# A later transpose, a shorter normalisation at three places and another order of the vector work in a four-stage transformer kernel

**Profile.** How to read it: one execution, slowest core, us unless ns; L and a number is a source line. 1 busy time by engine, 2 the same in 40 slices (tenths; PEclk the granted TensorE clock), 3 DMA queues, 4 the chain that set the end, 5 groups by cost and what they waited for, 6 DMA issues and landing times.

```text
span 398.0 us, 8000 instructions
## 1 busy us (share of the span) xinstructions
PE 365.6 (92%) x2544; PEld 328.7 (83%) x2544; DVE 299.9 (75%) x760; ACT 209.2 (53%) x472; POOL 127.9 (32%) x216
## 2 busy tenths in 40 slices
PE   7999999999899799999999889998989899999890
PEld 7999989999777567777777778898989899999780
DVE  6999999999964384895453365897979798986751
ACT  6676577766663133355335514646465555646451
POOL 4001244646336500031310288262626240402111
PEclk9999999999999799999999999999999999999996
DMA  7898521102234438433421132101011100000000
GB/s 225 297 319 231 149 79 55 40 27 82 85 89 145 166 108 244 120 105 107 140 87 54 53 94 62 45 26 55 29 53 34 49 27 2 26 2 28 0 30 26
DMA packets 28570, 35.81 MB, mean 90 GB/s; under 512 B 3697, under 2 KB 25713, under 8 KB 28273
## 3 DMA queue, kind: packets, MB, share of 16 engines
q1 hardware_dynamic: 19408, 21.52, 18.2%
q0 software_dynamic: 3072, 8.39, 6.7%
q10 hardware_dynamic: 6048, 5.38, 4.0%
HBM read 22.83 MB, written 12.45 MB: 89 GB/s over the span
## 4 chain that ended last, share of the span: by engine, by line
PE 42%; DVE 36%; issue 11%; ACT 5%; POOL 3%; DMA 1%; DVEq 0%; ACTq 0%; POOLq 0%
PE bank L423 14%; PE bank L602 10%; PE bank L623 9%; DVE st L1197 3%; DVE arena L1259 2%; PE bank L612 2%; DVE arena L1282 2%; PE bank L801 2%; PE bank L582 2%; ACT arena L1108 2%; POOL arena L1896 2%; DVE arena L1287 2%; PE bank L437 2%; DVE arena L1265 1%; DVE arena L1257 1%
## 5 line engine op out<-in xcount | busy, mean ns | idle before, releaser
L1817 POOL TENSOR_TENSOR ve<-mv,eps 128x2 f32<-128x2 f32 x32 | 8.5, 265 | 166.7 <-DVE mv L1201 112.3
L877 ACT ACTIVATE arena<-bank 128x256 f32<-128x256 f32 (+1 forms) x110 | 40.6, 409 | 34.3 <-PE bank L623 22.6
L602 PE MATMUL bank<-gu,arena 128*128 x156 | 53.8, 468 | 0.0
L623 PE MATMUL bank<-dn,arena 96*128 x156 | 42.2, 393 | 4.7 <-issue 2.9
L882 ACT ACTIVATE arena<-arena,nm,rs 128x256 f32<-128x256 f32 x48 | 26.2, 596 | 35.6 <-POOL nm L1825 35.5
L1896 POOL DMA_INDIRECT arena<-yg,ypos x32 | 31.7, 990 | 33.0 <-DMA yg<-arena 24.6
L623 PEld LDWEIGHTS bank<-dn,arena 96*128 96x128 f32 x156 | 29.3, 195 | 14.4 <-issue 6.6
L1467 DVE COPY arena<-bank 96x256 f32<-96x256 f32 x39 | 16.3, 418 | 32.6 <-PE bank L612 28.5
L1858 POOL DMA_INDIRECT xg<-x,pos x32 | 34.2, 1068 | 15.3 <-issue 8.1
L423 PE MATMUL bank<-arena 128*128 128x256 f32 (+2 forms) x192 | 32.7, 311 | 5.0 <-ACT arena L877 2.3
L423 PE MATMUL bank<-x_hi,w1q 128*128 128x256 f32 x128 | 34.9, 297 | 0.1
(11 more groups left out here) (287 smaller groups left out, 1147.4 us busy)
## 6 DMA issues: line engine op xcount, KB each, us to landing
arena<-xg SPq DMA_DIRECT2D x39, 128.0 KB, 2.1
yg<-arena ACTq DMA_DIRECT2D x39, 128.0 KB
arena<-in_xT SPq DMA_DIRECT2D x8, 256.0 KB, 4.8
x<-in_x SPq DMA_DIRECT2D x8, 256.0 KB, 4.2
out<-arena SPq DMA_DIRECT2D x8, 256.0 KB
gu<-in_w_gate SPq DMA_DIRECT2D x1, 1408.0 KB, 9.7
gu<-in_w_up SPq DMA_DIRECT2D x1, 1408.0 KB, 13.2
dn<-in_w_down SPq DMA_DIRECT2D x11, 128.0 KB, 6.2
```

The costliest lines, as they stand in the source:

```text
L602: last = pe.matmul(bank[BANK_GU[i % 2]][:, 0:2 * F], xtT[:, i % 2, chunk(k)], w[:, :, k, :, bass.ds(e, 1), :], start=k == 0, stop=k == KC - 1)
L623: last = pe.matmul(bank[BANK_Y][:, 0:C], hT[0:HALF, i % 2, q, :], dn[0:HALF, q, bass.ds(e, 1), :], start=q == 0, stop=q == 1)
L877: return act.activation(dst, src, ACT.Copy)
```

**Old kernel.**

| quantity | value |
|---|---|
| median of 3 runs | 398.26 us (397.56 to 398.37) |
| the profiled execution, its own time | 399.72 us |
| its span in the trace | 398.0 us |
| TensorE busy over the span | 365.6 us (92%) |
| VectorE busy | 299.9 us (75%) |
| ScalarE busy | 209.2 us (53%) |
| GpSimd busy | 127.9 us (32%) |
| mean granted TensorE clock | 0.982 |
| chain that ended last | TensorE 42%, VectorE 36%, issue 11%, ScalarE 5%, GpSimd 3%, DMA 1% |

**Task.**

```python
x = _layernorm(x + _L0_attn_ref(x, ...))   # RWKV time mixing, a scan over time
x = _layernorm(x + _L0_ffn_ref(x, ...))    # 8 experts, top 2, SiLU(gate) * up, down
x = _layernorm(x + _L1_attn_ref(x, ...))   # linear attention, 16 heads, elu + 1
x = _layernorm(x + _L1_ffn_ref(x, ...))    # sigmoid(x w1) * (x w2), times w3, ternary weights

# _L1_attn_ref
qp = jax.nn.elu(q) + 1.0
kp = jax.nn.elu(k) + 1.0
kv = jnp.einsum('bhsd,bhse->bhde', kp, v)
z = jnp.einsum('bhsd,bhd->bhs', qp, kp.sum(axis=2))[..., None]
attn = jnp.einsum('bhsd,bhde->bhse', qp, kv) / (z + EPS)

def _layernorm(x, axis=-1, eps=1e-05):
    m = jnp.mean(x, axis=axis, keepdims=True)
    v = jnp.var(x, axis=axis, keepdims=True)
    return (x - m) / jnp.sqrt(v + eps)
```

**Patch.** On TensorE the transpose of x2 (`turn_x2`) moves behind the last two `ternary` pieces, and at the last block the transpose of x3 moves ahead of `ternary_out(b, 2)`. On VectorE the keys and the query limits go ahead of the statistics of x2 and of `x3_low`; `x3_low` follows the query limits; `offset` and `x2_low` move later. At three normalisations (block 1 of x2, the last of x3 and of x4) the bias on GpSimd and the scaling on ScalarE are replaced by a short form: VectorE adds epsilon, GpSimd takes the power, VectorE subtracts the mean and scales. Filler products change in number.

```diff
-WARM, BRIDGE, WARM_C, WARM_END = 11, 16, (6, 4, 10, 5), (2, 6)
+SHORT = ((1, 2), (2, B), (3, B))
+WARM, BRIDGE, WARM_C, WARM_END = 11, 16, (6, 4, 6, 5), (4, 2)
 # TensorE, c_slot
                 if s == B:
-                    filler(bank[1], WARM_END[0])
-                    turn_x3(b)
                     filler(bank[1], WARM_END[1])
...
+                if s:
+                    ternary(b, HALF_PIECE)
                 if s == B - 1:
                     attention_out(s)
-                elif s:
+                if s:
+                    ternary(b, LAST_PIECE)
+                if 0 < s < B - 1:
                     turn_x2(s + 1)
-                if s:
-                    ternary(b, HALF_PIECE)
-                    ternary(b, LAST_PIECE)
                 if s < B - 1:
                     attention_out(s)
                 if s:
                     ternary_out(b, 1)
+                if s == B - 1:
+                    filler(bank[1], WARM_END[0])
+                    turn_x3(s)
 # ScalarE, c_slot
-                if s >= 2:
-                    normalise(3, x4[s % 2], x4[s % 2], s - 1)
                 if 0 < s < B:
                     query_exponents(s)
+                if 2 <= s <= B:
+                    normalise(3, x4[s % 2], x4[s % 2], s - 1)
                 if ffn:
                     tanh_half(s - 1, 0)
+                    f_high(s - 1, 0)
                 if 1 <= s < B - 1:
                     normalise(1, x2[(s + 1) % 2], x2[(s + 1) % 2], s + 2)
                 if ffn:
-                    f_high(s - 1, 0)
                     tanh_half(s - 1, 1)
...
+                if ffn:
+                    tanh_half(s - 1, HALF_PIECE)
+                    tanh_half(s - 1, LAST_PIECE)
                 if 1 <= s < B - 1:
                     x2_high(s + 1)
                 if ffn:
-                    tanh_half(s - 1, HALF_PIECE)
-                    tanh_half(s - 1, LAST_PIECE)
                     f_high(s - 1, HALF_PIECE)
                     f_high(s - 1, LAST_PIECE)
 # VectorE: the short form, and c_slot
+                elif NT - 1 in parts:
+                    stat_done(last)
+                    dve.tensor_scalar(ve[:, i, :], mv[:, i, :, 1], LN_EPS, None, ALU.add).then_inc(mv_ok[i], 1)
+            def normalise_here(i, dst, value):
+                dve.wait_ge(nm_ok[i], value)
                 for t in range(NT):
+                    last = dve.tensor_scalar(dst[:, t, :], dst[:, t, :], mv[:, i, t, 0:1], rs[:, i, t:t + 1],
+                                             ALU.subtract, ALU.mult)
+                last.then_inc(x_ok[i], 1)
...
+                if s == B:
+                    x3_low(B - 1)
                 if s >= 2:
                     block_out(s - 2)
+                if s == B + 1:
+                    normalise_here(3, x4[(B - 1) % 2], B)
                 if 1 <= s < B - 1:
-                    combined(s + 1)
+                    combine(s + 1, 0)
+                    combine(s + 1, 1)
...
                     keys(s)
-                if ffn:
-                    x3_low(s - 1)
                 if 0 < s < B:
                     query_limits(s)
+                if 1 <= s < B:
+                    x3_low(s - 1)
...
                     mask_kv(s)
                     queries(s)
-                if attn:
-                    offset(s)
+                if 1 <= s < B - 1:
+                    statistics(1, x2[(s + 1) % 2], s + 2)
                 if ffn:
                     gate_times(s - 1, 0)
                 if attn:
                     divide(s)
                 if ffn:
                     f_low(s - 1, 0)
+                if 0 < s < B:
+                    offset(s)
+                if ffn:
                     gate_times(s - 1, 1)
+                if s == 0:
+                    combine(1, 0)
+                    dve.wait_ge(mix0_ok, 5)
+                    statistics(1, x2[1], 2, (0,))
...
-                if s == 0:
-                    combined(1)
-                if 1 <= s < B - 1:
-                    x2_low(s + 1)
+                if s == 0:
+                    combine(1, 1)
+                    statistics(1, x2[1], 2, (1,))
...
+                if s == B - 1:
+                    normalise_here(2, x3[s % 2], B)
+                if ffn:
                     f_low(s - 1, HALF_PIECE)
                     f_low(s - 1, LAST_PIECE)
+                if 1 <= s < B - 1:
+                    x2_low(s + 1)
                 if s < B - 1:
                     attention_residual(s)
+                if s == 0:
+                    normalise_here(1, x2[1], 2)
 # GpSimd
+                if (i, value) in SHORT:
+                    pool.tensor_tensor(rs[:, i, :], ve[:, i, :], neghalf[:, :], ALU.pow).then_inc(nm_ok[i], 1)
+                    return
...
-            gather(2)
+            gather(2, (0,))
+            deviation(1, 2)
+            gather(2, (1,))
```

More of the change, by code:

```diff
@@ L1179, in c_slot @@
                 if s == 0:
-                    normalise(1, x2[1], x2[1], 2)
                     x2_high(1)
-                if attn:
+                if s < B - 1:
                     normalise(2, x3[s % 2], x3[s % 2], s + 1)
@@ L1190, in _, with stat_done, statistics @@
             stats_done = [0]
-            def statistics(i, dst, value):
+            def stat_done(op):
+                op.then_inc(stat_step, 1)
                 stats_done[0] += 1
-                dve.wait_ge(r_ok[i], value)
-                past(dve, nm_ok[i], value - 1)
-                for t in range(NT):
[L1197 to L1202, removed]
+                dve.wait_ge(stat_step, stats_done[0])
+            def statistics(i, dst, value, parts=range(NT)):
+                if NT - 1 in parts:
+                    dve.wait_ge(r_ok[i], value)
+                if 0 in parts:
+                    past(dve, nm_ok[i], value - 1)
+                for t in parts:
+                    last = dve.bn_stats(st[:, i, t, :], dst[:, t, :])
+                stat_done(last)
+                for t in parts:
+                    last = dve.bn_aggr(mv[:, i, t, :], st[:, i, t, :])
+                if (i, value) not in SHORT:
+                    last.then_inc(mv_ok[i], 1)
+                elif NT - 1 in parts:
+                    stat_done(last)
+                    dve.tensor_scalar(ve[:, i, :], mv[:, i, :, 1], LN_EPS, None, ALU.add).then_inc(mv_ok[i], 1)
+            def normalise_here(i, dst, value):
+                dve.wait_ge(nm_ok[i], value)
+                for t in range(NT):
+                    last = dve.tensor_scalar(dst[:, t, :], dst[:, t, :], mv[:, i, t, 0:1], rs[:, i, t:t + 1],
+                                             ALU.subtract, ALU.mult)
+                last.then_inc(x_ok[i], 1)
             dve.memset(ones[:, :], 1.0)
@@ L1591, in combine @@
                                          ALU.add).then_inc(mix0_ok, 1)
-                dve.wait_ge(mix0_ok, n + 1)
+                dve.wait_ge(mix0_ok, 3 * b + 1 + 2 * t)
                 last = dve.scalar_tensor_tensor(xb[:, t, :], yb[:, t, 1, :], topw[:, n, 1:2], xb[:, t, :], ALU.mult,
                                                 ALU.add)
-                if t == NT - 1:
-                    last.then_inc(r_ok[1], 1)
+                last.then_inc(r_ok[1] if t == NT - 1 else mix0_ok, 1)
             def x2_low(b):
@@ L1813, in deviation @@
             def deviation(i, value):
-                devs_done[0] += 2
                 pool.wait_ge(mv_ok[i], value)
                 past(pool, x_ok[i], value - 1)
+                if (i, value) in SHORT:
+                    pool.tensor_tensor(rs[:, i, :], ve[:, i, :], neghalf[:, :], ALU.pow).then_inc(nm_ok[i], 1)
+                    return
+                devs_done[0] += 2
                 pool.tensor_tensor(ve[:, i, :], mv[:, i, :, 1], eps[:, :], ALU.add).then_inc(dev_step, 1)
@@ L1888, in _, with gather @@
                 .then_inc(att_lo_ok, 1)
-            def gather(b):
+            def gather(b, parts=range(NT)):
                 past(pool, r_ok[1], b - 1)
                 source = yg[0:EARLY * P, :] if b == 0 else yg
-                for t in range(NT):
+                for t in parts:
                     n = NT * b + t
@@ L1915, in _ @@
                     deviation(3, s - 1)
-                if s + 1 < B:
+                if 1 <= s < B - 1:
                     deviation(1, s + 2)
```

**Effect.** New time over old: 1.0134, so slower.

The kernel after the change takes 403.33 us (median of 8 runs, 401.90 to 403.75) against 397.92 us before (8 runs, 396.61 to 398.96): ratio 1.0134, 95% interval 1.0116 to 1.0152. The change costs 5.4 us. The profiled executions took 403.6 and 399.72 us, with spans of 401.9 and 398.0 us.

A forecast was written before the change was run, and what follows sets the result against it. TensorE and VectorE were taken to bound the slots together through x3's chain of waits. From 398.3, the middle's loss of 2.9 less 1.1 at the ends gave 400.1, lowered to 399.2 us, range 395.0 to 402.2.

The forecast's parts named there:

- I credit about half, and with two outer slots some 2.5 us: Slots: turn_x2 no longer makes TensorE wait for an_low, 4.3 us over four slots; about half credited, some 2.5 us.
- the 0.4 us that it let the earlier pieces give back: Slots: earlier pieces return perhaps 0.4 us of the 0.69 us x2_low takes just before the residual of x3.
- the forecast's own sum: Whole kernel: 398.3 plus 2.9 lost in the middle minus 1.1 given back at the ends, 400.1 us.
- What was put on the path: Six slots: x2_low, query limits, moved statistics and offset lengthen the path by 0.9 us each, 5.4 us.
- x2_low just ahead of the residual: VectorE, each slot: x2_low, 0.69 us, stands before the residual of x3; earlier pieces give back perhaps 0.4 us.
- query limits ahead of x3_low: VectorE, each slot: query limits, 0.86 us, come between x3's high and low parts; counted as 0.4 us.
- statistics of x2 and offset moved: VectorE, each slot: both now stand ahead of the gate products, costing 0.2 us.
- Taking 0.9 us off the sum: Whole kernel: forecast lowered from 400.1 to 399.2 us because the slot terms seemed rather too large.
- The short normalisation at the head: Ahead of turn_x2(1): the short form saves about 1.3 us.
- The end: Tail: 1 us saved twice, but block 6's normalisation holds the first tanh; first saving lost, and 1.2 us more.

**Why the prediction was wrong.**

A slot is the time from one block's attend product to the next block's. The main cause of the loss of 5.4 us is that the new order lengthens the loop that sets each slot: residual of x3, its normalisation, its high and low part, the next block's first feed-forward piece, attend. Without row gathers, where nothing else disturbs the slots, each takes 19.60 us after and 18.87 before, and the whole kernels differ by 4.24 us (397.39 against 393.15). The other 1.2 us, which are within the noise of these four medians, would be what the gathers cost more after than before.

The forecast was 399.2 us, slower, with 402.2 as the upper end; the direction held, the time was 403.33.

**The step that failed: "I credit about half, and with two outer slots some 2.5 us"** for the wait of TensorE that the later transpose of x2 removes. The wait did go, but nothing was won. With the later transpose alone in the kernel before, the time rose from 397.63 to 399.12 us; with the transpose put back in the kernel after, it fell from 403.33 to 397.87. Of the 4.3 us of waiting in four slots the one slot without a gather had only 0.53, and there the last pieces came 0.43 us earlier once the wait was gone. That is all that it yielded, and the forecast had already counted it: the 0.4 us that it let the earlier pieces give back when it put x2_low at 0.3 us. The credit counted the same gain a second time. The low part of x2's transpose that moved along took 0.60 us of VectorE in front of the residual of x3, more than the 0.43, so each slot grew. A wait on an engine is a gain only if the slot ends earlier without it, and the path to the slot's end ran over VectorE. Without this credit the forecast's own sum would have been 402.6 us.

**What was put on the path: 0.9 us a slot forecast, 0.73 measured** in slots without a gather. The parts: x2_low just ahead of the residual, 0.3 us forecast, 0.19 measured (19.60 to 19.41 us with the transpose early); query limits ahead of x3_low, 0.4 forecast, 0.19 measured (19.60 to 19.41 with x3_low first); statistics of x2 and offset moved, 0.2 forecast, 0.36 left when both others are undone (19.22 against 18.86). In the kernel after the mechanism of the last was the one named: the gate product stands behind the moved offset on VectorE, 0.25 us later than before. With the other two undone, the later statistics also hold it through ScalarE, whose scaling of x2 stands ahead of the second tanh. That part had no run of its own.

**Taking 0.9 us off the sum** because the slot terms looked large had no basis in a row; they were 0.17 us a slot too large, about 1 us in six slots, and the credit taken against them was wrong by more.

**The short normalisation at the head: 1.3 us forecast.** Without gathers slot 0 is 1.31 us shorter (19.41 against 20.72). That the number is met so closely is in part luck: the transpose that it was to bring forward starts 2.23 us sooner after the first attend (8.31 instead of 10.54), and the rest is lost again on the way. The number of filler products in that slot was changed too, and no run parts the two. With gathers the slot is as long as before (21.25 against 21.17): the query limits go on late beside the gather, x3_low waits behind them, TensorE stands idle for 2.10 us and its clock falls to a level of 0.50 of full speed, 1.2 GHz. The Trainium skill, page "TensorE: Matmul & The Clock Gate", section "HAM oscillation", says that waits between bursts of products put the engine back to its low clock. The trace agrees, with 0.78 and then 0.50 granted after that idle time, which is shorter than the waits the page tells of.

**The end: a loss of 0.2 us forecast, 0.56 measured** (last attend to the end of the last scaling, 27.93 to 28.49 us). As forecast, block 6's normalisation held the first tanh, by 1.0 us, and the short form gave 1.03 us back (4.54 to 3.51 us from the start of the last sum). Not forecast: TensorE, left without work for 1.63 us by the late tanh and soon after for 0.71, did its last products at a granted clock of 0.65 and 0.50, 0.41 us each instead of 0.28, and that was 0.6 us. The idle time alone does not decide this: both waits stand alike in the traces with the transpose put back and without gathers, but there the clock stayed at 1.00 until the last product, and this end took 27.89 us. From the last scaling to the end of the span another 0.4 us were lost (4.45 to 4.83), and no run shows to what.

**Not in the sum at all: the gathers.** Beside a row gather an engine that waits for TensorE goes on 0.4 to 1.5 us late in the places looked at. Before, this hit the second tanh in slots 2 to 4 only (19.65 instead of 18.87 us); after, it hit slot 0 and slots 2 to 4 (20.24 instead of 19.60), and slot 1 began at the low clock (20.47). The gathers cost 4.8 us before (397.91 against 393.15) and 5.9 us after (403.33 against 397.39), of which 1.7 us in either kernel lie behind the last scaling and not in the slots. This is also why undoing one half gives more than its own length: with x3_low first the kernel took 397.57 us, with x2 turned early 397.87, and in both slots 2 to 4 take 19.45 us and a slot without a gather 19.41, where the kernel after has 20.24 and 19.60. The waits no longer fall on the gather, and the late starts vanish along with the 0.19 us. In slot 0 that holds for x3_low first alone (20.08 us); with x2 turned early the slot took 22.41, with 2.28 us of idle time and the low clock as in the kernel after.

**What to carry to other kernels.**

Before moving work into an engine's idle time, find the loop that sets the period, and ask of every moved operation whether it now stands inside that loop; 0.2 to 0.4 us of VectorE work inside it counted in each of six slots, while the removal of 0.53 us of TensorE idle time brought 0.43, less than the 0.60 us that the operation moved with it took. Count a gain once: a wait that goes and the earlier results that follow from it are the same gain. Look also at what a fixed order puts behind a late operand: the low part of a product waited here behind limits whose input came later. Where small reorderings give more than their own length, compare slots with and without the disturbing event before adding up terms.

**What the runs showed of the hardware.**

An engine that waits for products of TensorE while GpSimd works on four indirect gathers can go on late: a tanh on ScalarE 0.8 us after its products are recorded as ended, the query limits on VectorE 1.46 us after theirs, 0.9 and 0.8 us after the recorded end of the last gather instruction. Without gathers both followed 0.04 us after the products. It was seen on ScalarE and, in slot 0, on VectorE. The Trainium skill, page "Perfetto Trace Analysis", section "DMA Instruction — SWDGE (GPSIMD)", says that the recorded end of such an instruction is that of its descriptors, not of the data's arrival. So the gather may well be under way longer than its row shows; no run here shows what the waiting engine waits for.

TensorE's granted clock fell to 0.50 in the kernel after behind an idle time of 2.10 us in slot 0, and again at the end, behind 1.63 and 0.71 us. In two other traces it stayed at 1.00 with the same two waits at the end, so these did not bring the low clock each time.
